# Row maxima turned on VectorE in 32x32 blocks and placed by DMAs, in an attention and feed-forward kernel

## The chip, the cores and the metric

One core of one Trainium2 chip. The metric is the device time of the program in microseconds (us), median of several runs.

## The reference

One transformer layer in fp32 on one sequence of 4096 tokens of width 256. Attention: layer norm with gamma and beta, a product with `w_qkv`, 16 heads of width 16, causal softmax attention. Its output is added to x and normalised. Feed-forward: `silu(x w1) * (x w2)`, two layers of 1024 with gelu, a projection back to 256, the residual and a last norm.

```python
xn = (x - mu) * rsqrt(var + 1e-5) * gamma + beta
q, k, v = split(einsum("bne,fe->bnf", xn, w_qkv), 3)          # 16 heads of 16
sim = where(causal_mask, -max, einsum("bhqd,bhkd->bhqk", q * 16 ** -0.5, k))
x = layernorm(x + einsum("bhqk,bhkd->bhqd", softmax(sim), v))
```

The softmax needs the maximum of each row of `sim`, one for each head and query; the kernel subtracts it before the exponential.

## The kernel before

Attention is worked in 32 blocks `B`: 4 groups of 4 heads, and in each group 8 blocks of 512 queries. A block of place j = B mod 8 in its group looks at 512 (j + 1) keys. Two passes are made over the scores, a block apart:

- **The maxima.** For a block to come, `maximum` on TensorE (L1045) multiplies 128 queries with up to 512 keys, two heads at a time (a "unit"), and VectorE reduces each result to one column (L813 from PSUM; L808 from a ScalarE copy, L708; L816 with the causal mask). `row_maximum` (L825) joins the columns, and `negate_maximum` (L833, L836) writes the negated maxima as a high and a low fp32r part, so that they stand by queries on the partitions: `mneg`, 128 queries x 4 x 16 used columns (two halves of 8, of which two by two are used).
- **The turn.** The scores are computed with keys on the partitions, so the maxima are wanted as rows. `transpose_max` on TensorE (L1053) turns `mneg` by four 128x128 products with the identity into a PSUM bank, and `copy_max` on ScalarE (L714) copies the bank, 128x512, into `MR[:, B % 2, :]`.
- **The scores.** Each block has steps `s` of 128 keys each (the last three, on the diagonal, are packed: full width, 384 + 128 queries in one step, and 256 queries). `score` (L1066) first multiplies a matrix of ones with the rows of `MR`, which puts the negated maximum at every place of a PSUM bank, then adds the products of keys and queries (L1071), for two pairs of heads. `exponent` on ScalarE (L723) takes the exponential, `cut` on GpSimd (L621) zeroes what lies above the diagonal, and `product` on TensorE (L1088) multiplies with V into the bank `ACC`. The first `score` of a block waits for `mrow_done`, that is for `MR`.

A planner (`Schedule`) writes one list of operations, `PLAN.ops`. TensorE, ScalarE, VectorE and GpSimd each go through that list in order and do their part of each operation, so each engine's order is fixed. In step s the list has the scores of s, half of the step's units, the projections (`qk`, `v`), the products with V of the step before, the other half of the units, and then the `turns` and the `last`. The negation of block B is the last operation of step START[B] - 3; the turn `("maxT", B)` stands at the end of step START[B] - 2; step START[B] - 1 is the narrow one of 256 queries; then block B begins. Seven PSUM banks are dealt out by the planner to scores, units, projections and turns; each use waits until the bank's former use is read.

Queries and keys of a block to come are projected (`project_qk`, L1006), split by ScalarE (L689, L691) and GpSimd (L599), and stacked into the partitions they are wanted on by sixteen DMAs of 64 KB from SBUF to SBUF (`stack` and `fill`, L528), which SyncE issues in the order of the blocks: eight when the high part is there, eight more when the low part is. SyncE does little else in the attention part. After it the feed-forward part runs (names with `e_`), which has a 32x32 transpose on VectorE with DMAs of its own (L1344, L1244).

Of the kernel before, what the change touches and what calls it, by code (L numbers as in the profile page):

```python
# [6 lines left out]
fp32 = mybir.dt.float32  # L7
# [38 lines left out]
STACK_AHEAD = 8.0  # L46
LENGTHS = {"qk": (1900, 1100), "v": (1900, 500), "maxT": (600, 500), "acc": (600, 400), "direct": (1750, 1200)}
DEVIATIONS = ((0, 1), (1, 3), (3, NJ))
# [6 lines left out]
NEWTON = 3  # L55
COPIED = ("norm", "qk", "v", "maxT", "acc", "acc_copy")
INTRO_QK = 2
# [42 lines left out]
class Schedule:  # L100
# [3 lines left out]
    def __init__(self):  # L104
        self.items = [(B, n) for B in range(NB) for n in range(len(maxima_of(B)))]
        self.index = {item: at for at, item in enumerate(self.items)}
        self.ops = []
        self.intro()
        per_step = self.spread()
        after, turns, last = {}, {}, {}  # L110
        for B in range(INTRO_QK + 1, NB):
            first = next(s for s, items in enumerate(per_step) if any(b == B for b, _ in items))
            ahead, s = 0.0, first
            while s > 0 and ahead < STACK_AHEAD:
                s -= 1
                ahead += sum(self.cost(*item) for item in per_step[s])
            s = max(s, START[B - NQ + 1] if B >= NQ else 0)
            assert s < first
            if B < NJ:
                for stage, lead in (("scale", SCALE_LEAD), ("norm", NORM_LEAD)):  # L120
                    after.setdefault(max(0, s - lead), []).append((stage, B))
            after.setdefault(s, []).append(("qk", B))
        for B in range(1, NB):
            turns.setdefault(START[B] - MAX_AHEAD + 1, []).append(("maxT", B))
            if B // NJ % 2 == 0:
                after.setdefault(START[B] - MAX_AHEAD, []).append(("v", v_unit(B)))
            last.setdefault(START[B] - MAX_AHEAD, []).append(("neg", B))
            if B >= 2:
                turns.setdefault(START[B] - MAX_AHEAD + 1, []).append(("acc", B - 2))
                last.setdefault(START[B] - MAX_AHEAD + 2, []).append(("out", B - 2))  # L130
        after.setdefault(START[NB - 1] + 1, []).append(("acc", NB - 2))
        last.setdefault(START[NB - 1] + 2, []).append(("out", NB - 2))
        for s, (B, t) in enumerate(STEPS):
            self.ops += [("score", s, 0), ("score", s, 1)]
            units = []
            for item in per_step[s]:
                units.append(("unit",) + item)
                if item[1] == len(maxima_of(item[0])) - 1:
                    units.append(("rowmax", item[0]))
            half = (len(units) + 1) // 2  # L140
            self.ops += units[:half]
            self.ops += after.get(s, [])
            if s > 0 and t == 0:
                self.ops += [("av", s - 2), ("av", s - 1), ("acc_copy", B - 1)]
            elif s > 0 and t < steps_of(B) - 1:
                self.ops.append(("av", s - 1))
            self.ops += units[half:] + turns.get(s, []) + last.get(s, [])
            if (B, t) == (NB - 1, 4):
                self.ops += [("x1",), ("test",)]
        self.ops += [("x1_turn",), ("av", len(STEPS) - 2), ("av", len(STEPS) - 1), ("acc_copy", NB - 1),  # L150
                     ("first", 0), ("acc", NB - 1), ("out", NB - 1)]
        self.ops += [("first", n) for n in range(1, FIRST)]
        self.relays()
        self.count()

    def relays(self):
# [88 lines left out]
    def intro(self):  # L245
# [7 lines left out]
        ops += first[:half] + [("direct", 1, 0)] + first[half:] + [("rowmax", 0), ("neg", 0)]  # L253
        ops += [("stat", c) for c in range(4, NJ)] + [("direct", 1, 1), ("norm", 2), ("direct", 1, 2), ("maxT", 0),
                ("direct", 1, 3), ("qk", 2), ("v", 0)] + second + [("inverse", 2)]
# [33 lines left out]
    def count(self):  # L289

        self.bank, self.former = self.take_banks()
        self.order = {kind: [op[1] for op in self.ops if op[0] == kind] for kind in ("qk", "v", "maxT", "acc", "norm")}
        for kind in ("qk", "v", "maxT", "acc"):
            first = INTRO_QK if kind == "qk" else 0
# [48 lines left out]
def attend(nc, x, gamma, beta, wqk, wv, xres, ident, eps, KB, QX, banks, ff_weights, low_bits, early, x1T, x1_mean,  # L343
           x1_rstd, ff_scales, scales, w3_scale, first_done):

    with ExitStack() as ctx:
# [22 lines left out]
        rowmax = sb("rowmax", [P, NX, TI, 2, 2])  # L369
        mneg = sb("mneg", [P, TI, P], fp32r)  # L370
        ident_r = sb("ident_r", [P, P], fp32r)
        below = sb("below", [P, QB])
# [60 lines left out]
        mneg_done = sem("mneg_done")  # L433
        mt_ready = sem("mt_ready")
        mrow_done = sem("mrow_done")
# [51 lines left out]
        def stack_count(B):  # L487
            return 8 * 16 * qk_count(B)

        def xn_of(c):  # L490
# [18 lines left out]
        def _(sp):  # L509
# [40 lines left out]
            sp.dma_start(wvg[:, 1, :, :], wv[1, :, :].rearrange("p (c f) -> p c f", c=EC)).then_inc(wg_load[1], 16)  # L550
            for B in range(NB):
                if B >= INTRO_QK:
                    stack(B)
                if B % NJ == 0 and 0 < B < NB - NJ:
                    load_weights(B // NJ + 1)
            sp.wait_ge(v_ready, NU)
# [21 lines left out]
        def _(pool):  # L578
# [13 lines left out]
            pool.memset(V[:, :, :, D:VW], 1.0).then_inc(consts, 1)  # L592
            pool.memset(mneg[:, :, :].bitcast(fp32), 0.0).then_inc(consts, 1)

            def split(B):
# [59 lines left out]
        def _(act):  # L655
# [53 lines left out]

            def copy_max(B):  # L710
                act.wait_ge(mt_ready, B + 1)
                if B >= NM:
                    act.wait_ge(st_ready, st_count(START[B - NM + 1] - 1, GH - 1))
                act.activation(MR[:, B % NM, :], ring_bank("maxT", B)[:, :], ACT.Copy).then_inc(mrow_done, 1)  # L714

            def exponent(s, p):
# [34 lines left out]
            act.wait_ge(const_load, 32)  # L751
            act.wait_ge(consts, 6)
            act.wait_ge(rows_done, 6)
            for op in PLAN.ops:
# [8 lines left out]
                if op[0] == "v":  # L763
                    copy_v(op[1])
                if op[0] == "maxT":
                    copy_max(op[1])
                if op[0] == "unit" and op[1:] in PLAN.relay:
# [10 lines left out]
        def _(dve):  # L778
# [49 lines left out]
            def negate_maximum(B):  # L828
                dve.wait_ge(rowmax_done, B + 1)
                if B >= 1:  # L830
                    dve.wait_ge(mt_ready, B)
                column = mneg[:, :, :].rearrange("q i (a y p s) -> q i a y p s", a=2, p=2, s=2)
                dve.tensor_scalar(column[:, :, :, 0, :, 0], rowmax[:, B % NX, :, :, :], -1.0, None, ALU.mult)\  # L833
                   .then_inc(mneg_hi, 1)
                dve.wait_ge(mneg_hi, B + 1)
                dve.scalar_tensor_tensor(out=column[:, :, :, 0, :, 1], in0=rowmax[:, B % NX, :, :, :], scalar=-1.0,  # L836
                                         in1=column[:, :, :, 0, :, 0].bitcast(fp32), op0=ALU.mult, op1=ALU.subtract)\
                   .then_inc(mneg_done, 1)

            def invert_sums(B):  # L840
# [65 lines left out]
            def constants():  # L906
                dve.memset(ACC[:, :], 0.0).then_inc(acc_zero, 1)
                dve.wait_ge(consts, 2)
                dve.tensor_copy(ident_r[:, :], ident[:, :]).then_inc(ones_done, 1)
                pairs = ident[:, :].rearrange("q (a y p s) -> q p y a s", a=2, p=2, s=2)  # L910
# [18 lines left out]
            constants()  # L929
            dve.wait_ge(consts, 6)  # L930
            for op in PLAN.ops:
# [24 lines left out]
        def _(pe):  # L956
            def ring_free(*use):
# [17 lines left out]
                if former[0] == "v":  # L975
                    pe.wait_ge(v_done, former[1] + 1)
                if former[0] == "maxT":
                    pe.wait_ge(mrow_done, former[1] + 1)
                if former[0] == "acc":
# [68 lines left out]

            def transpose_max(B):
                ring_free("maxT", B)  # L1050
                pe.wait_ge(mneg_done, B + 1)
                for i in range(TI):
                    last = pe.matmul(ring_bank("maxT", B)[:, P * i:P * (i + 1)], mneg[:, i, :], ident_r[:, :],  # L1053
                                     start=True, stop=True)
                last.then_inc(mt_ready, 1)

            def score(s, p):
                B, t = STEPS[s]
                if t == 0 and p == 0:
                    pe.wait_ge(mrow_done, B + 1)  # L1060
                for n, (tile, q, at) in enumerate(parts(B, t)):
# [64 lines left out]
            pe.wait_ge(consts, 2)  # L1126
            pe.wait_ge(ones_done, 3)
            pe.wait_ge(acc_zero, 1)
            for op in PLAN.ops:
# [12 lines left out]
                if op[0] == "unit":  # L1142
                    maximum(op[1], op[2])
                if op[0] == "maxT":
                    transpose_max(op[1])
                if op[0] == "score":
# [645 lines left out]
```

## Time and profile before

| | |
|---|---|
| median of 3 runs | 2283.96 us (2283.95 to 2284.26) |
| span of the profiled execution | 2282.9 us |
| busy: PE (TensorE) | 2258.2 us, 99% |
| busy: PEld (weight loads of TensorE) | 1396.3 us, 61% |
| busy: DVE (VectorE) | 1739.9 us, 76% |
| busy: ACT (ScalarE) | 1630.2 us, 71% |
| busy: POOL (GpSimd) | 201.5 us, 9% |
| DMA queue of SyncE | 67392 packets, 56.03 MB, 9.3% of the 16 DMA engines |

PE's busy time rests on ends that are modelled, as matmuls are pipelined. SPq is SyncE's DMA queue: a row with it is the time in which the queue issues a DMA, not the transfer. Times in a timeline are the start and the length in us; instructions of one kind in a row are merged. "[idle <-X]" is the time in which the engine stood idle before the row, and what ended it.

### The profile page before, as it was taken

The numbers are of one execution on the slowest core, as the hardware profiler recorded it, in microseconds if no ns is written. First come the engines' busy times: TensorE is split into PE (matmuls) and PEld (weight loads), VectorE is DVE, ScalarE is ACT, GpSimd is POOL, SyncE is SP. The second block draws the span as 40 slices with busy tenths as digits, with TensorE's granted clock in tenths as the row PEclk, the third lists the DMA queues.
The fourth block names the chain that finished last, engine by engine and source line by source line (L and its number), as shares of the span: only waits on it lengthen the run. The fifth ranks groups of instructions, "written<-read, shape, count | busy, mean of one in ns | idle before, by whom it ended". The sixth has DMA issues, their size and how long they took to land. (4 is left out here: it accounts for less than half of the span.)

```text
span 2282.9 us, 40342 instructions
## 1 busy us (share of the span) xinstructions
PE 2258.2 (99%) x15338; PEld 1396.3 (61%) x15338; DVE 1739.9 (76%) x3748; ACT 1630.2 (71%) x3087; POOL 201.5 (9%) x237
## 2 busy tenths in 40 slices
PE   8999999999999999999999999999999999999998
PEld 5555555555555556555555555554588888888887
DVE  8898999888889897888989898996435445544543
ACT  4677888889999898889989899999723333432332
POOL 3211100011000102000010201001100000000000
PEclk9999999999999999999999999999999999999999
DMA  3110001100000200000020000205410000000000
GB/s 102 32 26 15 6 20 40 38 20 20 20 20 1 59 20 20 20 20 19 1 56 20 20 20 20 77 1 168 152 42 15 5 19 19 10 10 19 15 5 20
DMA packets 72292, 70.17 MB, mean 31 GB/s; under 512 B 41632, under 2 KB 51744, under 8 KB 70688
## 3 DMA queue, kind: packets, MB, share of 16 engines
q1 hardware_dynamic: 67392, 56.03, 9.3%
q0 software_dynamic: 4704, 11.53, 1.7%
q8 instruction: 122, 2.00, 0.4%
q14 instruction: 74, 0.61, 0.1%
HBM read 28.20 MB, written 4.19 MB: 14 GB/s over the span
## 5 line engine op out<-in xcount | busy, mean ns | idle before, releaser
L723 ACT ACTIVATE PR<-bank 128x512 f32<-128x512 f32 (+1 forms) x2176 | 1094.0, 592 | 71.9 <-PE bank L1071 67.7
L813 DVE TENSOR_REDUCE pm<-bank 128x1 f32<-128x512 f32 x1422 | 920.9, 684 | 131.6 <-PE bank L1045 112.6
L1088 PE MATMUL bank<-PR,V 128*17 128x512 f32 (+3 forms) x4608 | 553.2, 562 | 0.3 <-POOL PR L621 0.3
L1486 PE MATMUL bank<-e_hid,e_h_sb 128*128 128x512 f32 x2048 | 466.1, 389 | 0.0
L1066 PE MATMUL bank<-MR,ones 64*128 64x512 f32 (+3 forms) x2304 | 458.5, 384 | 0.8 <-DVE pm L813 0.2
L1486 PEld LDWEIGHTS bank<-e_hid,e_h_sb 128*128 128x128 f32 x2048 | 383.9, 188 | 81.1 <-DVE e_hid L1356 1.5
L1308 ACT ACTIVATE e_tmp<-bank,scales 128x512 f32<-128x512 f32 x128 | 88.3, 690 | 322.8 <-PE bank L1486 322.7
L1066 PEld LDWEIGHTS bank<-MR,ones 64*128 64x128 f32 x2304 | 234.3, 185 | 77.7 <-ACT PR L723 41.9
L816 DVE CUSTOM_DVE_ANT_0 bank<-bank,below 128x256 f32<-128x256 f32 (+3 forms) x512 | 240.0, 514 | 33.0 <-PE bank L1045 31.9
L708 ACT ACTIVATE mx_sb<-bank 128x512 f32<-128x512 f32 x370 | 221.6, 599 | 60.2 <-PE bank L1045 54.4
L808 DVE TENSOR_REDUCE pm<-mx_sb 128x1 f32<-128x512 f32 x370 | 250.3, 676 | 1.0 <-ACT mx_sb L708 0.8
L1045 PEld LDWEIGHTS bank<-KA,QX 64*128 64x128 f32 x992 | 125.9, 183 | 196.7 <-ACT PR L723 80.8
L1045 PE MATMUL bank<-KA,QX 64*128 64x512 f32 (+3 forms) x992 | 235.5, 437 | 2.0 <-DVE pm L816 0.5
L1435 DVE CAST e_hid<-e_tmp 128x512 fp32r<-128x512 f32 x128 | 54.1, 423 | 237.5 <-ACT e_tmp L1308 237.5
L1071 PE MATMUL bank<-QX,KA 64*128 64x512 f32 x992 | 193.0, 378 | 0.0
L1045 PEld LDWEIGHTS bank<-KA,QA 64*128 64x128 f32 x736 | 94.9, 185 | 144.8 <-DVE pm L813 60.6
L1088 PEld LDWEIGHTS bank<-PR,V 128*17 128x17 f32 x4608 | 82.3, 95 | 151.1 <-issue 96.0
L1045 PE MATMUL bank<-KA,QA 64*128 64x512 f32 (+2 forms) x736 | 171.4, 433 | 2.4 <-DVE pm L813 0.8
L621 POOL TENSOR_SCALAR_AFFINE_SELECT PR<-PR 128x512 f32<-128x512 f32 (+1 forms) x96 | 78.7, 820 | 800.8 <-ACT PR L723 800.8
L1071 PE MATMUL bank<-QA,KA 64*128 64x512 f32 (+2 forms) x736 | 142.0, 374 | 0.0
L1356 DVE TENSOR_TENSOR e_hid<-e_tmp,e_hid 128x512 fp32r<-128x512 f32 x192 | 132.4, 689 | 5.3
L1468 PE MATMUL bank<-QX,KB 128*128 128x512 f32 x496 | 114.0, 389 | 1.7 <-PEq L328 1.7
(138 smaller groups left out, 1723.4 us busy)
## 6 DMA issues: line engine op xcount, KB each, us to landing
xnT<-in_h_dram SPq DMA_DIRECT2D x8, 1024.0 KB, 4.9
KA<-qk_hi SPq DMA_DIRECT2D x88, 64.0 KB, 2.2
KA<-qk_lo SPq DMA_DIRECT2D x88, 64.0 KB, 2.2
QX<-qk_hi SPq DMA_DIRECT2D x80, 64.0 KB, 2.2
QX<-qk_lo SPq DMA_DIRECT2D x80, 64.0 KB, 2.2
xres<-in_x_dram SPq DMA_DIRECT2D x8, 512.0 KB, 8.3
e_h_sb<-in_h_dram POOLq DMA_DIRECT2D x2, 2048.0 KB, 10.8
e_h_sb<-in_h_dram POOLq DMA_DIRECT2D x1, 4096.0 KB, 23.7
```

The source lines that it names most:

```text
L708: act.activation(mx_sb[:, k % NRB, :], ring_bank("unit", B, n, 0)[:, :], ACT.Copy).then_inc(mx_copied, 1)
L723: act.activation(PR[:, s % NPB, h, off:QB], ring_bank("score", s, h)[:, off:QB], ACT.Exp).then_inc(exp_done, 1)
L808: dve.reduce_max(pm[:, B % 2, i, a, p, 1 + c:2 + c], mx_sb[:, k % NRB, :], AX.X).then_inc(mx_done, 1)
L813: dve.reduce_max(pm[:, B % 2, i, a, p, 1 + c:2 + c], bank[:, :], AX.X).then_inc(mx_done, 1)
L816: dve.tensor_tensor_reduce(out=own, in0=own, in1=below[:, QB - P * (i + 1):QB], scale=1.0, scalar=-3.0e38, op0=ALU.add, op1=ALU.max, accum ...
L1045: pe.matmul(ring_bank("unit", B, n, a)[:, 0:width], q_slot(B)[rows(a), p, P * i:P * (i + 1)], k_slot(chunk_block(B, c))[rows(a), p, 0:widt ...
L1066: pe.matmul(ring_bank("score", s, h)[:, at:at + QB - q], ones[rows(a), p, :], MR[rows(a), B % NM, q:QB], start=True, stop=False)
L1071: done = pe.matmul(ring_bank("score", s, h)[:, at:at + QB - q], k_slot(chunk_block(B, tile // TI))[rows(a), p, keys], q_slot(B)[rows(a), p ...
L1088: last = pe.matmul(ACC[32 * h:32 * h + VW, q:QB], V[:, v_tile(B, tile), GH * (B // NJ % 2) + h, :], PR[:, s % NPB, h, at:at + QB - q], sta ...
L1356: dve.tensor_tensor(hid[:, buffer, 1, c, :], tmp[:, u % NTMP, :], hid[:, buffer, 0, c, :].bitcast(fp32), ALU.subtract).then_inc(parts_done, 1)
L1468: last = pe.matmul(RING[2 * (o % 3) + at][:, :], w[:, c, P * o:P * (o + 1)], x1T[:, part, c, :], start=(c == 0 and part == 0), stop=(c == ...
L1486: last = pe.matmul(RING[(4 + n) % NR][:, :], w[:, c, P * o:P * (o + 1)], hid[:, (T + layer) % 2, part, c, :], start=(c == 0 and part == 0) ...
```

## The change

The four identity products, the PSUM bank they need, the ScalarE copy and the rounded copy of the identity go. `mneg` shrinks to 32 columns for each 128 queries. After the two instructions of the negation VectorE waits for the second of them and for the DMAs of the block before, and turns the whole of `mneg` (128x128) within 32x32 blocks into `mturn`. SyncE then places it: for each half a of the heads and each of the four 32-partition groups b one DMA moves 4 partitions of 4 x 32 elements into four rows of `MR`. That makes eight DMAs a block, 2 KB each, in runs of 32 elements. The first score waits for all eight. The rest of `MR` is zeroed once by GpSimd at the start. SyncE's order of turns and stackings is now a list of its own: sorted by step, a negation counts for its own step and a projection for the next.

```diff
-LENGTHS = {"qk": (1900, 1100), "v": (1900, 500), "maxT": (600, 500), "acc": (600, 400), "direct": (1750, 1200)}
+LENGTHS = {"qk": (1900, 1100), "v": (1900, 500), "acc": (600, 400), "direct": (1750, 1200)}
+ISSUED = {"qk": 1, "neg": 0, "turn": 0.5}
...
-            turns.setdefault(START[B] - MAX_AHEAD + 1, []).append(("maxT", B))
...
+    def issue_order(self):
+        step, found = 0, []
+        for op in self.ops:
+            if op[0] == "score":
+                step = op[1]
+            if op[0] in ISSUED:
+                found.append((step + ISSUED[op[0]], op))
+        self.issues = [op for _, op in sorted(found, key=lambda f: f[0])]
...
+        def mrow_count(B):
+            return 16 * 2 * (P // BLOCK) * (B + 1)
...
-            for B in range(NB):
-                if B >= INTRO_QK:
-                    stack(B)
...
+            def turn_max(B):
+                sp.wait_ge(mx_turned, B + 1)
+                if B >= NM:
+                    sp.wait_ge(st_ready, st_count(START[B - NM + 1] - 1, GH - 1))
+                for a in range(2):
+                    for b in range(P // BLOCK):
+                        target = MR[HALF * a:HALF * a + 4, B % NM, :].rearrange("r (i b q) -> r b i q", i=TI, q=BLOCK)
+                        sp.dma_start(target[:, b, :, :].bitcast(fp32), mturn[BLOCK * b + 4 * a:BLOCK * b + 4 * a + 4, :, :])\
+                          .then_inc(mrow_done, 16)
+
+            for op in PLAN.issues:
+                if op[0] == "neg":
+                    turn_max(op[1])
+                if op[0] == "qk":
+                    stack(op[1])
...
+            pool.memset(MR[:, :, :].bitcast(fp32), 0.0).then_inc(consts, 1)
...
-            def copy_max(B):
-                act.wait_ge(mt_ready, B + 1)
...
-                act.activation(MR[:, B % NM, :], ring_bank("maxT", B)[:, :], ACT.Copy).then_inc(mrow_done, 1)
...
+                dve.wait_ge(mneg_done, B + 1)
+                if B >= 1:
+                    dve.wait_ge(mrow_done, mrow_count(B - 1))
+                dve.transpose(mturn[:, :, :].rearrange("q i c -> q (i c)"),
+                              mneg[:, :, :].bitcast(fp32).rearrange("q i c -> q (i c)")).then_inc(mx_turned, 1)
...
-                dve.tensor_copy(ident_r[:, :], ident[:, :]).then_inc(ones_done, 1)
...
-                for i in range(TI):
-                    last = pe.matmul(ring_bank("maxT", B)[:, P * i:P * (i + 1)], mneg[:, i, :], ident_r[:, :],
-                                     start=True, stop=True)
-                last.then_inc(mt_ready, 1)
...
-                    pe.wait_ge(mrow_done, B + 1)
+                    pe.wait_ge(mrow_done, mrow_count(B))
```

## Rows read from the trace of the kernel before

**Rows 1.** Busy time of a stretch: length, PE, PEld, DVE, ACT, POOL, PEclk, DMA share, GB/s.
```profile
489.00:874.00 385.00, 384.11 (x2996) 204.31 (x2992) 342.82 (x738) 348.33 (x687) 40.32 (x48) 1.00 0.09 23
```

**Rows 2.** A group by line: busy us, mean ns; idle before, releaser.
```profile
L714 ACT ACTIVATE MR<-bank 128x512 fp32r<-128x512 f32 x32 | 19.1, 598 | 8.7 <-PE bank L1053 8.7
```

**Rows 3.** Timeline (start, length in us) around the start of block 27.
```profile
1330.41 0.18 DVE L836 SCALAR_TENSOR_TENSOR mneg<-rowmax,mneg 128x16 fp32r<-128x16 f32 x1
...
1331.63 0.66 PE L1053 MATMUL bank<-ident_r,mneg 128*128 128x128 f32 x4
...
1333.50 0.72 PE L1066 MATMUL bank<-MR,ones 64*128 64x512 f32 x2
...
1334.61 0.93 PE L1045 MATMUL bank<-KA,QX 64*128 64x512 f32 x4
...
1335.47 1.49 PE L1088 MATMUL bank<-PR,V 128*17 128x384 f32 x24
```

**Rows 4.** Timeline: negation and first score of blocks 1, 7 and 31.
```profile
56.52 0.17 DVE L836 SCALAR_TENSOR_TENSOR mneg<-rowmax,mneg 128x16 fp32r<-128x16 f32 x1
...
60.89 0.50 PE L1066 MATMUL bank<-MR,ones 64*128 64x512 f32 x2
...
395.58 0.59 SPq L528 DMA_DIRECT2D KB<-qk_lo  x1
...
396.19 0.18 DVE L836 SCALAR_TENSOR_TENSOR mneg<-rowmax,mneg 128x16 fp32r<-128x16 f32 x1
...
401.15 1.20 SPq L528 DMA_DIRECT2D QX<-qk_hi  x2
...
403.74 0.60 PE L1066 MATMUL bank<-MR,ones 64*128 64x512 f32 x2
...
1558.75 0.18 DVE L836 SCALAR_TENSOR_TENSOR mneg<-rowmax,mneg 128x16 fp32r<-128x16 f32 x1
...
1560.85 0.39 PE L1066 MATMUL bank<-MR,ones 64*128 64x512 f32 x2
```

**Rows 5.** SyncE's DMA issues: timeline, one line's durations, issue to landing (last column).
```profile
42.17 1.23 SPq L528 DMA_DIRECT2D KA<-qk_lo  x2
43.44 1.23 SPq L528 DMA_DIRECT2D QX<-qk_lo  x2
...
1673.70 21.45 SPq L1244 DMA_DIRECT2D e_x_rows<-e_turned  x32
...
L537 SPq DMA_DIRECT2D gb<-in_gamma_dram x1: 391/391/391, 0.8 to 0.8; - x1
...
KA<-qk_hi SPq DMA_DIRECT2D x88, 64.0 KB, 2.2
...
e_x_rows<-e_turned SPq DMA_DIRECT2D x224, 16.0 KB, 1.8
```

**Rows 6.** Timeline: a transpose on VectorE, and a small DMA with its reader.
```profile
1672.43 1.25 DVE L1344 STREAM_TRANSPOSE e_turned<-xres 128x1024 f32<-128x1024 f32 x1
...
1611.71 0.55 SPq L570 DMA_DIRECT2D below<-low_part  x1
1614.10 0.27 DVE L903 TENSOR_REDUCE low_bits<-below 1x1 int32<-1x128 f32 x1 [2.42 <-DMA below<-low_part]
```

**Rows 7.** Timeline of the start: zeroing on GpSimd, first statistics on VectorE.
```profile
3.18 0.57 POOL L593 MEMSET mneg<- 128x512 f32 x1
...
5.64 1.41 DVE L784 BATCH_NORM_STATS2 stats<-xres 128x6 f32<-128x256 f32 x4 [1.24 <-DMA xres<-in_x_dram]
```

**Rows 8.** TensorE's clock (stretches as in rows 1) and the V projection (timeline).
```profile
45.00:52.00 7.00, 6.73 (x27) 5.33 (x26) 4.78 (x15) 0.60 (x1) 2.84 (x3) 0.51 0.12 29
...
1630.00:1636.00 6.00, 4.07 (x20) 2.99 (x19) 0.60 (x2) 2.20 (x5) 1.32 (x2) 1.00 0.00 0
...
33.82 1.95 PE L1031 MATMUL bank<-wvg,xnT 128*128 128x128 f32 x16
...
46.01 3.75 PE L1031 MATMUL bank<-wvg,xnT 128*128 128x128 f32 x16
```

More of the change, by code:

```diff
@@ L55 @@
 NEWTON = 3
-COPIED = ("norm", "qk", "v", "maxT", "acc", "acc_copy")
+COPIED = ("norm", "qk", "v", "acc", "acc_copy")
+ISSUED = {"qk": 1, "neg": 0, "turn": 0.5}
 INTRO_QK = 2
@@ L153, in __init__ @@
         self.relays()
+        self.issue_order()
         self.count()
+    def issue_order(self):
[6 more added lines that the diff above has]
+        self.issues = [op for _, op in sorted(found, key=lambda f: f[0])]
     def relays(self):
@@ L253, in intro @@
         ops += first[:half] + [("direct", 1, 0)] + first[half:] + [("rowmax", 0), ("neg", 0)]
-        ops += [("stat", c) for c in range(4, NJ)] + [("direct", 1, 1), ("norm", 2), ("direct", 1, 2), ("maxT", 0),
+        ops += [("stat", c) for c in range(4, NJ)] + [("direct", 1, 1), ("norm", 2), ("direct", 1, 2),
                 ("direct", 1, 3), ("qk", 2), ("v", 0)] + second + [("inverse", 2)]
@@ L291, in count @@
         self.bank, self.former = self.take_banks()
-        self.order = {kind: [op[1] for op in self.ops if op[0] == kind] for kind in ("qk", "v", "maxT", "acc", "norm")}
-        for kind in ("qk", "v", "maxT", "acc"):
+        self.order = {kind: [op[1] for op in self.ops if op[0] == kind] for kind in ("qk", "v", "acc", "norm")}
+        for kind in ("qk", "v", "acc"):
             first = INTRO_QK if kind == "qk" else 0
@@ L369, in attend @@
         rowmax = sb("rowmax", [P, NX, TI, 2, 2])
-        mneg = sb("mneg", [P, TI, P], fp32r)
-        ident_r = sb("ident_r", [P, P], fp32r)
+        mneg = sb("mneg", [P, TI, BLOCK], fp32r)
+        mturn = sb("mturn", [P, TI, BLOCK])
         below = sb("below", [P, QB])
@@ L433, in attend @@
         mneg_done = sem("mneg_done")
-        mt_ready = sem("mt_ready")
+        mx_turned = sem("mx_turned")
         mrow_done = sem("mrow_done")
@@ L550, in _ @@
             sp.dma_start(wvg[:, 1, :, :], wv[1, :, :].rearrange("p (c f) -> p c f", c=EC)).then_inc(wg_load[1], 16)
-            for B in range(NB):
-                if B >= INTRO_QK:
-                    stack(B)
-                if B % NJ == 0 and 0 < B < NB - NJ:
-                    load_weights(B // NJ + 1)
+            def turn_max(B):
[12 more added lines that the diff above has]
+                    stack(op[1])
+                    if op[1] % NJ == 0 and op[1] < NB - NJ:
+                        load_weights(op[1] // NJ + 1)
             sp.wait_ge(v_ready, NU)
@@ L708, in relay @@
                 act.activation(mx_sb[:, k % NRB, :], ring_bank("unit", B, n, 0)[:, :], ACT.Copy).then_inc(mx_copied, 1)
-            def copy_max(B):
-                act.wait_ge(mt_ready, B + 1)
-                if B >= NM:
-                    act.wait_ge(st_ready, st_count(START[B - NM + 1] - 1, GH - 1))
-                act.activation(MR[:, B % NM, :], ring_bank("maxT", B)[:, :], ACT.Copy).then_inc(mrow_done, 1)
             def exponent(s, p):
@@ L751, in _ @@
             act.wait_ge(const_load, 32)
-            act.wait_ge(consts, 6)
+            act.wait_ge(consts, 7)
             act.wait_ge(rows_done, 6)
@@ L764, in _ @@
                     copy_v(op[1])
-                if op[0] == "maxT":
-                    copy_max(op[1])
                 if op[0] == "unit" and op[1:] in PLAN.relay:
@@ L830, in negate_maximum @@
                 if B >= 1:
-                    dve.wait_ge(mt_ready, B)
-                column = mneg[:, :, :].rearrange("q i (a y p s) -> q i a y p s", a=2, p=2, s=2)
-                dve.tensor_scalar(column[:, :, :, 0, :, 0], rowmax[:, B % NX, :, :, :], -1.0, None, ALU.mult)\
+                    dve.wait_ge(mx_turned, B)
+                column = mneg[:, :, 0:8].rearrange("q i (a p s) -> q i a p s", a=2, p=2, s=2)
+                dve.tensor_scalar(column[:, :, :, :, 0], rowmax[:, B % NX, :, :, :], -1.0, None, ALU.mult)\
                    .then_inc(mneg_hi, 1)
                 dve.wait_ge(mneg_hi, B + 1)
-                dve.scalar_tensor_tensor(out=column[:, :, :, 0, :, 1], in0=rowmax[:, B % NX, :, :, :], scalar=-1.0,
-                                         in1=column[:, :, :, 0, :, 0].bitcast(fp32), op0=ALU.mult, op1=ALU.subtract)\
+                dve.scalar_tensor_tensor(out=column[:, :, :, :, 1], in0=rowmax[:, B % NX, :, :, :], scalar=-1.0,
+                                         in1=column[:, :, :, :, 0].bitcast(fp32), op0=ALU.mult, op1=ALU.subtract)\
                    .then_inc(mneg_done, 1)
+                dve.wait_ge(mneg_done, B + 1)
[3 more added lines that the diff above has]
+                              mneg[:, :, :].bitcast(fp32).rearrange("q i c -> q (i c)")).then_inc(mx_turned, 1)
             def invert_sums(B):
@@ L929, in _ @@
             constants()
-            dve.wait_ge(consts, 6)
+            dve.wait_ge(consts, 7)
             for op in PLAN.ops:
@@ L976, in ring_free @@
                     pe.wait_ge(v_done, former[1] + 1)
-                if former[0] == "maxT":
-                    pe.wait_ge(mrow_done, former[1] + 1)
                 if former[0] == "acc":
@@ L1047, in maximum @@
                       .then_inc(mx_ready, 1)
-            def transpose_max(B):
-                ring_free("maxT", B)
-                pe.wait_ge(mneg_done, B + 1)
-                for i in range(TI):
-                    last = pe.matmul(ring_bank("maxT", B)[:, P * i:P * (i + 1)], mneg[:, i, :], ident_r[:, :],
-                                     start=True, stop=True)
-                last.then_inc(mt_ready, 1)
             def score(s, p):
@@ L1126, in _ @@
             pe.wait_ge(consts, 2)
-            pe.wait_ge(ones_done, 3)
+            pe.wait_ge(ones_done, 2)
             pe.wait_ge(acc_zero, 1)
@@ L1143, in _ @@
                     maximum(op[1], op[2])
-                if op[0] == "maxT":
-                    transpose_max(op[1])
                 if op[0] == "score":
```

## The prediction

> **What bounds the kernel now.** I read the busy time by stretches first. In the attention part (39 to 1626 us, four passes of eight blocks; its second pass stands for it) TensorE counts as busy nearly all the time, ScalarE and VectorE for about nine tenths [rows 1]. None of the three has room; TensorE, whose queue is fixed in program order, sets the pace, so an instruction at which TensorE stands still costs its full wait unless the other two then let it catch up. Next I looked at what the change touches: the group of the ScalarE copy [rows 2]; the identity products come with the timeline. Third, the timeline around one block start (block 27) [rows 3] and the same two instructions at other blocks [rows 4]: the negation on VectorE ends at 1330.59 (1330.41 + 0.18), the products run at 1331.63, and the first score of the new block, the first reader of the maxima's rows, starts at 1333.50. So 2.91 us lie between the negation's end and the first need of its result. Last, what a DMA costs the queue that issues it and how long it takes to land [rows 5, 6], and where TensorE's clock fell [rows 8].
>
> **What goes.** Four products a block: 0.66 us in the timeline [rows 3], 32 times: up to 21 us of TensorE. The copy, 0.6 us x 32 = 19 us of ScalarE [rows 2]; it frees a PSUM bank sooner too. If nothing else changed, I would expect about 0.6 x 32 = 19 us less. The cast of the identity at the start (once) lies ahead of the wait for x and gives nothing [rows 7].
>
> **What comes, off the path.** VectorE gets one transpose a block. The trace has the same operation on 1024 columns at 1.25 us [rows 6]; the small negation takes 0.18 [rows 3], so (1.25 - 0.18) / 1024 = 1.04 ns a column and 180 + 128 x 1.04 = 310 ns for 128 columns; bounds 0.18 and 1.25 us. 32 x 0.31 = 10 us of VectorE, which falls into the stall below. The zeroing of the row buffer on GpSimd, 1024 columns against 512 in 0.57 us, so about 1.1 us, ends near 4.9 us; VectorE's first statistics wait for x until 5.64 [rows 7], so it is free (cost if that cover went: 1.1 us, once).
>
> Here a rule of the Trainium skill speaks for the change: "VectorE: DVE Perf Modes", section "Rules for kernel authors", has the VectorE transpose as the fastest for 32x32 work. The transpose alone does look cheaper than the products in the rows above, but the rule leaves out the placing, which decides here.
>
> **What comes, on the path.** After the transpose SyncE waits for it, then issues eight DMAs, and the first score waits for all of them. No row shows a DMA of four partitions in SBUF. The nearest: of 64 KB from SBUF to SBUF two are issued in 1.23 us; of 16 KB 32 are issued in 21.45 us, 0.67 each; 0.5 KB takes 0.55 us. Size hardly counts. The cheapest that reads DRAM takes 391 ns [rows 5, 6]. In a run of the 64 KB ones a pair starts 1.27 us after the pair before (0.59 each and gaps of 0.04), 0.635 a DMA, and I take that; bounds 0.43 (391 ns and the gap of 0.04) and 0.67. From issue to landing: 1.8 us for the 16 KB pieces, 2.2 for 64 KB, 2.4 for the 0.5 KB one [rows 5, 6]; I take 1.8, as the new pieces are 2 KB each in short runs. SyncE starts 0.02 us after VectorE's transpose ends (1673.68 to 1673.70 [rows 5, 6]).
>
> Chain: 0.03 wait + 0.31 transpose + 0.03 to SyncE + 7 x 0.635 = 4.45 to the last issue + 1.8 to land + 0.1 for TensorE to start = 6.7 us; with 0.67 spacing 7.0. I take 6.8; bounds 5.3 (0.43 spacing) and 7.6 (0.67 spacing, landing 2.4).
>
> The time at hand is 2.8 to 3.0 us in the 21 blocks 8 to 14, 16 to 22 and 24 to 30 (mean 2.91; block 27 stands in rows 3 for them). Of the 31 pairs the first, block 1, has 4.20, and the last, block 31, has 1.92; blocks 2 to 6 have 3.99, 3.38, 3.04, 5.19 and 4.52 (with block 1 a sum of 24.3); block 7 has 7.37, block 15 has 6.03 and 23 has 7.64, as a query/key projection lies in there [rows 4]; block 0 has 10.7, ahead of the first score. Delay of the block's start = 6.8 less that time: 21 x 3.89 = 81.7; blocks 1 to 6: 6 x 6.8 - 24.3 = 16.5; block 15: 0.8; block 31: 4.9. Sum 103.9 us over 29 blocks. The removed 0.66 us does not come off: it only lengthens TensorE's wait. In blocks 0, 7 and 23 it does: -1.9. Together +102.
>
> What of this is given back? At the block's start the trace shows TensorE's following four maxima products spread over 1334.61 to 1335.47, 0.86 us, where two pairs take about 0.5 when nothing holds them, because VectorE and ScalarE are behind [rows 3]. After a wait of over 4 us neither is. I take 0.5 us a block, 29 x 0.5 = 14; bounds 0 and 1.5 (44).
>
> **The clock.** TensorE would now stand idle for about 6.8 - 2.91 + 0.66 = 4.5 us at 29 block starts. The trace shows a full clock (2.4 GHz) nearly throughout and one fall to half (1.2 GHz) at 45 us, after a stretch in which products came thinly, each waiting for VectorE; it lasted nearly 7 us, and sixteen products of the V projection took 3.75 us in it, against 1.95 for the unit before. At 1630 to 1636, with 4.07 of 6 us busy, it did not fall [rows 8]. So a fall is likely after most of the new waits, not after all: I take two in three. Price: at most half of the nearly 7 us (3.4), but part of the stretch is spent in the wait itself; I take half of that, 1.7. 29 x 2/3 x 1.7 = 33 us; bounds 0 and 29 x 3.4 = 99.
>
> The page "TensorE: Matmul & The Clock Gate" of the Trainium skill, section "Why this matters for your kernels", warns of idle gaps between bursts of matmuls, after which the clock is halved. By that rule nearly each wait would bring a fall, and the sum would hold 49 us for it in place of 33.
>
> **SyncE's own queue.** Eight issues a block, 5.1 us, stand in line with the sixteen of each stacking. By the operation list the turn of block B is always issued ahead of a stacking planned for the same or the next step, and no stacking is still being issued when a negation ends: the nearest, of block 9, issues its last at 395.58 and ends at 396.17, before the negation of block 7 ends (396.37) [rows 4]. Behind a turn, the stacking of block 10 may begin at 401.8 in place of 401.15, some eight steps before its first reader: no cost. If it came too late, each stacking so delayed would cost up to the 5.1 us.
>
> **Sum.** 2283.96 + 102 - 14 + 33 = 2405 us. The profiled execution's span is 2282.9, 1.1 under the median of the three; durations are taken from it unscaled.
>
> **Rivals.**
> (a) The wait comes, the clock holds or pays little: 2284 + 102 - 14 = 2372. For it: short idle stretches in the trace pass without a fall. Against it: the one fall came with far less idle time than 4.5 us.
> (b) DMAs of so few partitions are issued at the pace of the cheapest rows, 0.43: chain 5.3. Then 21 x 2.39 + (31.8 - 24.3) + 3.4 = 61, less 14, and 3.0 us idle is perhaps too short for the clock: 2331. Against it: all three kinds of SBUF to SBUF DMA take 0.55 to 0.60, whatever their size.
> (c) Faster: the issues cost next to nothing, and the whole chain hides under the time at hand. The place is SyncE's queue between the transpose and the last issue. With 0.37 us ahead and 1.8 for landing, 0.7 us are left for seven spacings: at 0.1 us each the block starts would be on time, and as spacing goes to 0.02 the freed 0.6 x 32 = 19 us come out: 2265. No row is near 0.1. "DMA: Bandwidth & Descriptors" of the Trainium skill, section "Issuing engines are not separate DMA queues", calls the time to initiate a DMA usually small against the DMA itself; by that rule this rival would be the outcome. The rows contradict it: 0.6 of 2.2 us, and eight in a line outlast a landing.
> (d) Dearer: no recovery and a fall at each wait, or a pile-up with the stackings: up to 2284 + 102 + 99 = 2485.
>
> **How the numbers follow.** Forecast (wait with most clock falls) 0.60, (a) 0.20, (b) 0.10, (c) 0.02 with 0.01 more for a chain just hidden, (d) 0.07. The range reaches from above (b) to below (d)'s end: 2340 to 2470. A change under 0.2% (4.6 us) can't be told from none here: faster 0.02, same 0.01, slower 0.97.
>
> **What would show it.** After the change: eight DMA issues of about 0.6 us behind each transpose; the first score of each block (same line as now) idle for over 4 us with a DMA as releaser, some 130 us in total; about 6.8 us from the negation's end to it; rows by stretches with a clock under 1.00 in the attention part, and none in the feed-forward part; the span longer only between 39 and 1626 us. Wrong would be a spacing far from 0.6, a landing far from 1.8, or block-to-block times that grow by less than the wait, which would mean that ScalarE or VectorE was the bound and TensorE had room.

## The result and the profile after

The changed kernel takes 2456.69 us (median of 4 runs, 2455.75 to 2459.31) against 2284.11 us before: ratio 1.0756, 95% interval 1.0741 to 1.0771. That is 172.6 us more, and lies inside the predicted range of 2340 to 2470; the forecast was 2405 us. The profiled execution has a span of 2454.1 us (before: 2282.9).

By stretches (length, PE, PEld, DVE, ACT, POOL, PEclk, DMA share, GB/s) all engines have less to do per microsecond than in [rows 1], and the clock is below full; in the last 654 us, feed-forward work, TensorE is busy for 642.95 us, and for 642.93 in the same stretch of the kernel before (1628.83 to 2282.83).

```profile
560.00:1500.00 940.00, 869.70 (x6540) 458.60 (x6540) 748.85 (x1615) 752.71 (x1479) 89.19 (x107) 0.95 0.08 21
...
1800.00:2454.00 654.00, 642.95 (x3088) 540.22 (x3084) 320.11 (x675) 222.04 (x324) 4.01 (x5) 1.00 0.10 26
```

The list of waits (engine, line, what was waited for; us in total, times, longest) names two new ones: the first score of a block on the placed rows, 28 times, and one single wait of 20 us at the maxima (L1068).

```profile
PEld bank L1081 <- DMA MR<-mturn: 119.8, 28, 8.1
PE bank L1081 <- DMA MR<-mturn: 111.6, 28, 7.9
...
PE bank L1068 <- issue: 20.1, 1, 20.1
```

The two L1081 rows are one wait seen twice, by the weight load and by the matmul. The timeline around block 27, the block of [rows 3], with the eight issues and the wait:

```profile
1468.34 0.18 DVE L857 SCALAR_TENSOR_TENSOR mneg<-rowmax,mneg 128x16 fp32r<-128x16 f32 x1
1468.56 0.31 DVE L863 STREAM_TRANSPOSE mturn<-mneg 128x128 f32<-128x128 f32 x1
...
1468.90 5.49 SPq L574 DMA_DIRECT2D MR<-mturn  x8
...
1470.73 0.47 PE L1068 MATMUL bank<-KA,QX 64*128 64x512 f32 x2
...
1475.50 0.79 PE L1081 MATMUL bank<-MR,ones 64*128 64x512 f32 x2 [4.31 <-DMA MR<-mturn]
...
1476.82 2.06 ACT L746 ACTIVATE PR<-bank 128x512 f32<-128x512 f32 x4 [4.86 <-PE bank L1086]
```

From the negation's end, 1468.52, to the first score it is 6.98 us where before it was 2.91. TensorE idles 4.31 us, and ScalarE 4.86 after it. And the clock around it, in the columns of the stretches above:

```profile
1465.00:1470.00 5.00, 5.00 (x46) 2.50 (x43) 4.85 (x14) 4.27 (x9) 1.09 (x2) 1.00 0.07 16
1470.00:1475.50 5.50, 1.19 (x13) 0.73 (x10) 2.61 (x6) 1.87 (x6) 2.64 (x4) 0.78 0.02 3
1475.50:1479.00 3.50, 3.50 (x20) 2.03 (x24) 0.96 (x2) 2.06 (x4) 0.00 (x0) 0.50 0.02 5
1479.00:1482.00 3.00, 3.00 (x38) 1.57 (x34) 1.88 (x6) 1.29 (x3) 0.00 (x0) 0.86 0.00 0
1482.00:1490.00 8.00, 8.00 (x65) 4.21 (x59) 7.77 (x16) 7.64 (x16) 0.00 (x0) 1.00 0.00 0
```

The clock fell to half (1.2 GHz) in the wait and stayed there for more than the block's first 3.5 us of work. The trace's record of the granted clock has such a fall at the start of 28 blocks (all but 0, 7, 15 and 23), 3.4 us long or more. The transposes and the issues, one line each (ns min/median/max):

```profile
L574 SPq DMA_DIRECT2D MR<-mturn x256: 626/637/863, 29.8 to 1725.2; - x128
L863 DVE STREAM_TRANSPOSE mturn<-mneg x32: 310/311/313, 29.4 to 1720.1; 128x128 f32<-128x128 f32 x32
```

### The profile page after: what moved, and what is told of

It reads as the page before. It is cut to its first block and busy times, and to the rows that moved or that the text cites. A ratio compares the mean times of both kernels' runs of the same rounds, so it can differ in the third digit from the quotient of the medians.

```text
span 2454.1 us, 40341 instructions
## 1 busy us (share of the span) xinstructions
PE 2298.2 (94%) x15210; PEld 1401.4 (57%) x15210; DVE 1747.7 (71%) x3779; ACT 1617.1 (66%) x3055; POOL 201.3 (8%) x238
## 5 line engine op out<-in xcount | busy, mean ns | idle before, releaser
L1103 PE MATMUL bank<-PR,V 128*17 128x512 f32 (+3 forms) x4608 | 571.7, 580 | 0.3 <-POOL PR L650 0.3
L1081 PE MATMUL bank<-MR,ones 64*128 64x512 f32 (+3 forms) x2304 | 463.9, 397 | 112.4 <-DMA MR<-mturn 111.6
L1081 PEld LDWEIGHTS bank<-MR,ones 64*128 64x128 f32 x2304 | 232.4, 191 | 193.6 <-DMA MR<-mturn 119.8
L1068 PE MATMUL bank<-KA,QX 64*128 64x512 f32 (+3 forms) x992 | 238.0, 447 | 22.1 <-issue 20.1
L1068 PEld LDWEIGHTS bank<-KA,QX 64*128 64x128 f32 x992 | 127.6, 189 | 220.0 <-ACT PR L746 80.1
L1068 PEld LDWEIGHTS bank<-KA,QA 64*128 64x128 f32 x736 | 95.2, 188 | 145.4 <-DVE pm L834 55.5
L1068 PE MATMUL bank<-KA,QA 64*128 64x512 f32 (+2 forms) x736 | 172.3, 438 | 1.9 <-DVE pm L834 0.5
```

What stands on the lines that cost most here:

```text
L1068: pe.matmul(ring_bank("unit", B, n, a)[:, 0:width], q_slot(B)[rows(a), p, P * i:P * (i + 1)], k_slot(chunk_block(B, c))[rows(a), p, 0:widt ...
L1081: pe.matmul(ring_bank("score", s, h)[:, at:at + QB - q], ones[rows(a), p, :], MR[rows(a), B % NM, q:QB], start=True, stop=False)
L1103: last = pe.matmul(ACC[32 * h:32 * h + VW, q:QB], V[:, v_tile(B, tile), GH * (B // NJ % 2) + h, :], PR[:, s % NPB, h, at:at + QB - q], sta ...
```

## Experiments

Theory: the loss has three parts. SyncE's order at the start holds back the stacking of block 2; a chain of some 7 us, most of it eight DMA issues in a line, does not fit into the time at hand; and the clock falls in the waits. The rivals are named with each run.

### SyncE's order at the start

```diff
-        step, found = 0, []
+        step, found = -1, []
```

In the changed kernel the negation of block 1, made in step 0, and all that is listed ahead of the first score both count as step 0, and a projection gets one on top. So the turn of block 1 sorts ahead of the stacking of block 2, which was projected long before. The timeline of SyncE's queue, changed kernel and then this one (the last row, block 1's turn, has five of its eight issues, as the view ends at 60 us):

```profile
29.76 32.79 SPq L574 DMA_DIRECT2D MR<-mturn  x16
62.59 1.27 SPq L543 DMA_DIRECT2D QX<-qk_hi  x2
```

```profile
29.64 5.59 SPq L574 DMA_DIRECT2D MR<-mturn  x8
35.96 1.27 SPq L543 DMA_DIRECT2D QX<-qk_hi  x2
...
57.07 3.40 SPq L574 DMA_DIRECT2D MR<-mturn  x5
```

> Only SyncE's order at the start differs from the changed kernel: the stacking of block 2 is issued ahead of the turn of block 1. Theory (order): in the changed kernel the turn of block 1 stands first, so SyncE waits for a negation that ends at 56.9 us and the stacking begins at 62.6 in place of 35.7; TensorE then stands still for 20.2 us. Undone, that wait goes: 2457 - 21 = 2436 us (2431 to 2438). Rival (the long first wait is the turn's own DMAs and the halved clock, not the order): 2450 or more.

Measured: 2440.81 us (2438.7 to 2442.0), ratio to before 1.0681 (1.0663 to 1.0699). 15.9 us come back, not 21: the wait of 20 us is gone, but block 1 now has the 2.5 us wait and the halved clock that the late start had covered. The order theory holds, with a smaller size than expected. The falls of the clock at the 28 blocks stay.

### Three of eight issues on GpSimd

```diff
                     for b in range(P // BLOCK):
+                        if a == 1 and b >= 1:
+                            continue
...
+            def turn_rest(B):
+                pool.wait_ge(mx_turned, B + 1)
...
+                for b in range(1, P // BLOCK):
...
+                    pool.dma_start(target[:, b, :, :].bitcast(fp32), mturn[BLOCK * b + 4:BLOCK * b + 8, :, :])\
+                        .then_inc(mrow_pool, 16)
```

> As e1_order, and three of the eight DMAs of a turn are issued by GpSimd instead of SyncE. Theory (issues in a line are on the path): SyncE issues five at 0.69 us, so the chain falls from 6.94 to 0.37 + 4 x 0.69 + 1.75 = 4.9 us, 28 waits shrink by 2.0 each = 57 us; TensorE's idle stretches fall from 4.3 to 2.2 us and most falls of the clock go too, about 45 us more: 2436 - 100 = 2335 us (2320 to 2380, the upper end if the clock still falls). If a DMA issued by GpSimd takes longer than 1 us each, the chain ends there and the gain is smaller. Rival (the landing or the transpose is the cost, not the issuing): 2436, no change.

Measured: 2345.37 us (2342.27 to 2346.8), ratio 1.0262 (1.0245 to 1.0279): 95.4 us less than with all eight on SyncE. Timeline of block 27 in this kernel:

```profile
1379.37 0.18 DVE L871 SCALAR_TENSOR_TENSOR mneg<-rowmax,mneg 128x16 fp32r<-128x16 f32 x1
...
1379.93 3.43 SPq L577 DMA_DIRECT2D MR<-mturn  x5
...
1380.20 1.72 POOL L673 DMA_DIRECT2D MR<-mturn  x3 [1.54 <-DVE mturn L878]
...
1384.47 0.29 PEld L1097 LDWEIGHTS bank<-MR,ones 64*128 64x128 f32 x2 [2.56 <-DMA MR<-mturn]
1384.47 0.79 PE L1097 MATMUL bank<-MR,ones 64*128 64x512 f32 x2 [2.25 <-DMA MR<-mturn]
```

The chain is 4.92 us (1379.55 to 1384.47), as expected, and the mean clock over 560 to 1500 us is 0.98 against 0.95. The bytes, the number of DMAs and the transpose are unchanged, and so is the time from the end of SyncE's last issue to the first score, 1.11 us here (1383.36 to 1384.47) and in the changed kernel (1474.39 to 1475.50). What got shorter is the line of issues. Of the 95.4 us the stretches from negation to first score, summed over the 32 blocks, make 61.2 (229.97 us to 168.75). The other 34.2 go with fewer and shorter falls of the clock: 14 block starts have one in place of 28, and TensorE works 48.8 us in them in place of 125.5.

### The same chain with two steps more to hide in

```diff
+def turn_at(B):
+    return START[B] - min(TURN_AHEAD, START[B] - START[B - 1]) if B else START[0]
...
-            last.setdefault(START[B] - MAX_AHEAD, []).append(("neg", B))
+            last.setdefault(turn_at(B), []).append(("neg", B))
...
-            due[START[item[0]] - MAX_AHEAD] = total
+            due[turn_at(item[0])] = total
```

with `TURN_AHEAD = 5`, on top of the order put right.

> As e1_order, and the maxima of a block are due, and negated and turned, two steps earlier, except for blocks 1, 9, 17 and 25, whose predecessor has three steps only. Theory (the chain of 6.9 us costs only what the time at hand leaves open): the time at hand grows from 2.9 to about 8 us, so the waits go in 27 blocks and stay at about 4 us in four; what is left is the kernel before without its identity products, 2284 - 19, plus 16 for the four waits and up to 10 for the clock: 2285 us (2270 to 2300). Rival (the loss is not the wait but what the change adds to VectorE and to the DMA queue): 2436, no change. Second rival (due times two steps earlier cost the planner as much): 2300 to 2340.

Measured: 2309.88 us (2308.28 to 2311.55), ratio 1.0113 (1.0096 to 1.013). 131 us of the 157 are gone with all eight DMAs still issued by SyncE. The list of waits:

```profile
PE bank L1088 <- DMA MR<-mturn: 11.6, 4, 3.7
```

Four waits are left, of the 29: about 3.65 us at blocks 9, 17 and 25, and 0.6 at block 31; block 1 has none, as other work holds it back for longer than the chain. The time is above the band of the first theory and in that of the second rival: due times two steps earlier have a price of their own, measured below.

### TensorE kept at work in the wait

```diff
                 if t == 0 and p == 0:
+                    if FILL[B]:
+                        ring_free("score", s, 0)
+                    for _ in range(FILL[B]):
+                        pe.matmul(ring_bank("score", s, 0)[:, :], ident[:, :], below[:, :], start=True, stop=True)
                     pe.wait_ge(mrow_done, mrow_count(B))
```

`FILL` is two to five by block (eight in block 31, none in 0, 7, 15 and 23), on top of the order put right. Work is only added.

> As e1_order, and TensorE does three to five products of the identity with a constant (0.86 us each at the full clock) ahead of each block's wait for the turn, two or three where the wait is short and none in blocks 0, 7, 15 and 23; their results are overwritten. Work is added, the waits for the DMAs remain. Theory (the halved clock is what the loss exceeds the waits by): the clock stays at 1.00 and the time falls by its price, about 45 us: 2390 us (2375 to 2410). Rival (the clock's price is hidden behind ScalarE and VectorE, and the excess is the refilling of the queues after each wait): 2436 or more.

Measured: 2394.82 us (2394.22 to 2396.27), ratio 1.0484 (1.0467 to 1.0502): 46.0 us less than the 2440.81 without the added products. Block 27's timeline, and a stretch around it:

```profile
1418.54 5.50 SPq L576 DMA_DIRECT2D MR<-mturn  x8
...
1420.76 4.56 PE L1080 MATMUL bank<-below,ident 128*128 128x512 f32 x10
1425.25 0.50 PE L1087 MATMUL bank<-MR,ones 64*128 64x512 f32 x2
...
1426.28 0.94 PE L1070 MATMUL bank<-KA,QX 64*128 64x512 f32 x4
...
1427.15 1.49 PE L1109 MATMUL bank<-PR,V 128*17 128x384 f32 x24
```

```profile
1415.00:1440.00 25.00, 25.00 (x188) 12.91 (x188) 19.53 (x43) 18.70 (x39) 3.75 (x5) 1.00 0.01 2
```

The first score comes no sooner (7.09 us after the negation), the clock stays full there, and the time falls by 46 us. With the falls gone the kernel is 110.6 us over the kernel before. The waits can be measured apart from that: the sum over the 32 blocks of the time from negation to first score is 119.2 us in the kernel before and 230.0 in the kernel with the order put right, 110.8 more.

That the two agree is in part luck. In the filled run itself the same sum is 236.4 us, 6.4 more than without the added products, which run past the landing in some blocks (7.80 us in place of 6.86 in block 9). All the time outside these stretches was 2163.7 us before, 2210.2 with the order put right (46.5 more) and 2156.8 with the filled wait: 6.9 us less than before, some 0.3 in most blocks. So 46 us is the clock's price net of what the other engines make up; about 7 us were made up, and where they come from was not tested.

### One step ahead, with the short chain

The split issue, the order put right and `TURN_AHEAD = 4` (blocks 1, 9, 17 and 25 stay at 3), to see if a version beats the kernel before.

> As e2_split (the order of block 2 put right, three of the eight DMAs issued by GpSimd), and the maxima of a block are due and turned one step earlier, except for blocks 1, 9, 17 and 25. Theory: the chain of 4.9 us now fits into about 5.5 us, so waits of 0.6 to 1.6 us stay in four blocks only and the clock does not fall after them; what is left is the kernel before without its identity products, which e3_ahead shows to give some 0.2 us a block rather than 0.66: 2284 - 5 + 6 = 2285 us (2275 to 2295). Rival (earlier due times themselves cost, as in e3_ahead, whose first blocks of a group lost 3 to 9 us): 2300 or more.

Measured: 2298.99 us (2298.84 to 2299.61), ratio 1.0064 (1.005 to 1.0078). The waits are nearly gone:

```profile
PE bank L1104 <- DMA MR<-mturn: 3.2, 2, 1.6
```

It is the best form of the change tried, and still 14.6 us over the kernel before: above the theory's band and 1 us below the rival's. By the times at which the blocks start, 9.1 of the 14.6 us are there by the start of block 3: as in the third experiment, the price of earlier due times is paid mostly at the start.

### No turn at all

The kernel before without `transpose_max`, its bank and `copy_max`, the rows of `MR` left at zero: the subtraction of the maxima is left out.

```diff
-            turns.setdefault(START[B] - MAX_AHEAD + 1, []).append(("maxT", B))
...
-                    pe.wait_ge(mrow_done, B + 1)
+                    pe.wait_ge(mneg_done, B + 1)
```

> The kernel before without the turn at all: no identity products, no ScalarE copy, nothing in their place. The rows of the maxima stay zero, so nothing is subtracted ahead of the exponential; the negation is still made and the first score of a block still waits for it. It shows the most that any cheaper turn can give. Step of the prediction: 0.6 us a block on TensorE's path, 32 x 0.6 = 19 us: 2265 us. Rival (ScalarE and VectorE have as little room, so that TensorE's freed time is mostly given away): 5 to 8 us, 2277 us.

Measured: 2270.36 us (2270.13 to 2271.71), ratio 0.994 (0.9926 to 0.9953). 14.0 us, 0.44 a block, between the two: two thirds of the 0.66 us that the products take comes out. The copy on ScalarE and the PSUM bank went with them, so the run does not say which of the three gave it. It is the most that a cheaper turn could have given at these due times.

### Earlier due times alone

The kernel before with its identity products, and the due times and the turn of the third experiment:

```diff
-            turns.setdefault(START[B] - MAX_AHEAD + 1, []).append(("maxT", B))
+            turns.setdefault(turn_at(B) + 1, []).append(("maxT", B))
```

> The kernel before, with its identity products, and the maxima due, negated and turned two steps earlier as in e3_ahead (not for blocks 1, 9, 17 and 25). It asks what of the 26 us that e3_ahead stays behind the kernel before is the price of the earlier due times alone. Theory (due times): e3_ahead still has three waits of 3.6 us with their falls of the clock, some 16 us, and would gain 14 by the products gone (e6_none); so the due times cost about 26 - 16 + 14 = 24 us: 2308 us. Rival (earlier due times cost nothing, the rest is the clock and VectorE's transposes): 2284 us.

Measured: 2300.63 us (2299.79 to 2300.73), ratio 1.0071 (1.0053 to 1.0089). So 16.5 us is the price of due times two steps earlier, not the 24 expected. It is no price for each block: in the traces block 1 starts 9.5 us later than in the kernel before (70.39 us, not 60.89) and block 2 12.6 us later, and the rest of the run adds 3.6. From the first score of block 0 to that of block 1 TensorE is busy for 27.17 us at a mean clock of 0.68 (39.7 to 70.4), against 20.03 at 0.84 before (39.3 to 60.9).

For the third experiment that leaves 25.6 - 16.5 + 14.0 = 23 us. Set against this run's block starts, it loses 5.7, 5.6 and 4.7 us from block 8 to 10, 16 to 18 and 24 to 26, together 16: the three waits of 3.65 us and what follows them, a fall of the clock among it. Everywhere else it gains 8 in all, where 14 were taken for the products, which is most of the rest of the 23.

## Why the prediction was right, and where its sizes were off

**The chain.** Predicted 6.7 to 7.0, taken 6.8; measured 6.86 to 6.98 in most blocks. The transpose takes 311 ns, the value drawn from the 1024-column one. The issue takes 637 ns, not 592: eight in 5.49 us make 0.69 each, a little over the upper bound of 0.67. From the last issue's start to the first score it was 1.75 us (1473.75 to 1475.50), against 1.8 and 0.1. Seven spacings that are 0.06 longer add 0.4, the landing takes 0.15 off: with the value of 6.8, which was taken between 6.7 and 7.0, most of that was covered. Rivals (b) and (c), which needed cheaper issues, fall by this row: few partitions do not make an issue cheaper.

**The delay.** Predicted 102 us for the whole, measured 110.8 as the sum of the longer stretches. The difference is in block 31, 9.65 us in place of 6.8 (2.8), in the chain of the other 28 blocks, on average 0.16 longer (4.5), and in blocks 0, 7 and 23, which were to start 1.9 us sooner and did so by 0.3 (1.6).

**Given back: a term taken too large, from a wrong reading.** The sum took 14 us off because ScalarE and VectorE would have caught up. I read the 0.86 us over which four maxima products at the start of block 27 are spread as those engines being behind [rows 3], and expected 0.5 of it back. In the run with the filled wait, at a full clock and after ScalarE had stood idle for 4.5 us, the same four products take as long: 1426.28 to 1427.15, 0.87 us. So that gap is not what an engine behind leaves. What that run does make up, 6.9 us over all blocks, is half of the 14. In the changed kernel it can't be told from the clock's price.

**The clock.** Right in kind, priced too low: 33 us predicted, 46.0 measured. The price of one fall was met, 46.0 / 28 = 1.6 us for 1.7 predicted. The share was wrong: with the order put right, a fall came with each of the 28 waits of over 2 us, not with two in three. The rule of the Trainium skill ("TensorE: Matmul & The Clock Gate", section "Why this matters for your kernels"), by which nearly every wait would bring a fall and 49 us be lost, came nearer than my share, and the trace agrees with it: 28 falls. With some 2.2 us of idle time in place of 4.3 half of them are left: in the split kernel 14 block starts have a fall. There the time over before is 61.1 us, the longer stretches make 49.6 of it, and 11.5 are left for the clock and all else.

**SyncE's order: the step that was wrong.** I wrote that the turn of a block is always ahead of a stacking planned for the same or the next step, and looked at that only for stackings that a turn might find in its way. At the start the same rule puts the turn of block 1, which waits until 56.9, ahead of a stacking that is ready at 35.7. The diff says it (`step, found = 0`). It cost 15.9 us, for which the sum had nothing. No rival has it either: (d) speaks of a pile-up with the stackings, but puts no turn ahead of a stacking that is ready.

**The products.** 19 us expected from their removal with the copy's, 14.0 measured, 0.44 us a block.

**The sum**, by what was measured: 15.9 (order) + 110.6 (waits, with the products gone) + 46.0 (clock) = 172.5, against a difference of 172.6. The three are the steps from run to run, so they must add up; that they are what their names say rests on the runs and traces above. Forecast: 0 + 102 - 14 + 33 = 121. All the misses lie on one side and add up to 51 us, and the time is 13 us inside the range. The upper part of the range was there for (d), not for the order.

**Rivals.** (a), a clock that holds, falls by the changed kernel's own trace and by the run with the filled wait. (d), which had a chance of 0.07, was the nearest, 28 us off where the forecast was 52: a fall at each wait and little recovery, but it gave a fall 3.4 us, twice what it cost.

## What to carry to other kernels

A transfer made of many small DMAs costs its issues first: count them, take the issue's spacing from the queue's rows, add one landing, and hold the sum against the time between the last producer and the first reader, not against engine totals. When an order is sorted out of a plan, follow what the sort does to the items ahead of the first step, for there everything shares one key. A wait on the engine that sets the pace was lost here nearly in full (110.8 us of them, about 7 made up), and the falls of the clock that it brought cost two fifths more (46.0). Work that is planned earlier to hide a chain has to fit in at the start too: there most of its price was paid.

## What was not expected of the hardware

- An issue of 2 KB from four partitions takes SyncE's queue 637 ns, more than the 592 ns of 64 KB from 32 partitions. Three such issues on GpSimd took 1.72 us, 0.57 each, no dearer than on SyncE.
- The last turn landed late. Behind its eight issues SyncE goes on to loads from DRAM, and GpSimd, ahead of the eighth, to loads of weights; the first score of block 31 came 3.78 us after the end of the eighth issue, against 1.1 in other blocks (1474.39 to 1475.50):

```profile
1720.39 5.40 SPq L574 DMA_DIRECT2D MR<-mturn  x8
...
1724.75 1.68 POOL L679 DMA_DIRECT2D KB<-in_w_dram  x2
...
1725.89 0.85 SPq L587 DMA_DIRECT2D scales<-in_s_dram  x2
1726.79 0.65 SPq L587 DMA_DIRECT2D scales<-in_h1s_dram  x1
...
1729.57 0.80 PE L1081 MATMUL bank<-MR,ones 64*128 64x512 f32 x2 [7.92 <-DMA MR<-mturn]
```

The runs with the order put right and with the filled wait show the same at that block (9.65 and 9.81 us from negation to first score). With five of the eight on SyncE it was 4.85 us, and in the third experiment, with all eight on SyncE and the same loads of SyncE's behind them, 6.87, the first score 1.09 us after the eighth issue's end. So neither SyncE's loads nor the eight issues alone explain it. What sets the runs apart is when GpSimd issues its first load of weights, 1 MB. In the three late runs it does so 0.4 us ahead of SyncE's eighth issue; in the third experiment 3.6 us after that issue's end,

```profile
1588.41 1.68 POOL L686 DMA_DIRECT2D KB<-in_w_dram  x2
```

and in the two kernels with split issues after SyncE's last as well. So the last turn is late where the weights are on their way before it. That GpSimd's load is the cause was not tested by a run of its own.
